# Two-layer feature crossing in split fp32: layer 1's copy of x comes to PSUM by DMA and ScalarE, the last sums move to VectorE, and the prologue is reordered

## The chip, the cores and the metric

The kernel runs on one core of one Trainium2 chip. The metric is the device time of one execution in microseconds (us), as the median of several runs.

## The reference

The input x has 512 samples of 32 fields by 64 elements. Each of two layers multiplies every row of its hidden tensor with every field of x, element by element, and mixes the products with a weight matrix. The hidden half of layer 0's output feeds layer 1.

```python
hidden = x                                      # (512, 32, 64)
for i, (w, b) in enumerate([(w0, b0), (w1, b1)]):
    z = einsum('bhd,bfd->bhfd', hidden, x).reshape(B, H * F, D)
    y = relu(einsum('bcd,oc->bod', z, w) + b[None, :, None])   # 128 outputs
    if i == 0: hidden, direct = y[:, :64], y[:, 64:]
    else:      direct = y
    finals.append(direct)
out = concatenate(finals, axis=1).sum(-1)       # (512, 192)
```

## The kernel before

The columns are the 512 x 64 = 32768 pairs of sample and element. They are cut into 64 blocks of 512 columns; one block fills one PSUM bank. `iteration(b)` is written once for each engine, and each engine runs its own list in order; only semaphores tie the lists together. Blocks 3 to 50 are six trips of a loop whose body is eight blocks (`blocks`, L115); the blocks ahead and behind are written out.

TensorE multiplies in a reduced fp32 form (fp32r). To keep full precision each operand is split into a high part (ScalarE copies it to fp32r) and a low part (VectorE or GpSimd subtracts), and high x high, high x low and low x high are summed. Some tiles (`whole`, L563) are multiplied as plain fp32 instead.

In steady state `iteration(b)` works on layer 1 of block b, on the matmuls of layer 0 of block b+2 and on the squares (products of x with shifted x) for block b+3:

- **SyncE** issues all steady DMAs in one queue: `copy_y0` (L208) waits for `relu0(b+2)` and copies the hidden rows `y0r` to 128 partitions as `hid8` (4 DMAs); `load` (L177) brings x for the squares (5 DMAs, waits for `s_sql`); once in four blocks `load_xq` and `copy_xs` (L187, L196) bring x for four blocks, split, into the ring `xs`.
- **TensorE** (L583): `broadcast` (L532) multiplies a 0/1 matrix `pick` with `xs`, which puts 8 fields, each on 16 partitions, into the PSUM buffer `xb`; four such matmuls a block, one ahead of each product. Then come `high_terms`, `whole`, `high_a`, `low_terms` for unit pair 0/1, `layer0` of block b+2 (which ends in `rest_terms`, L497, for the 17th shift), `low_a`, and the same for pair 2/3.
- **VectorE** (L483): `form` (L466) multiplies `xb` with `hid8` into `zb` (PSUM, even units) or `za` (SBUF, odd units); `low_b` (L478) subtracts, twice a pair.
- **ScalarE** (L395): `high_b` twice, `high_a`, the eight `sum1` of block b-1 (relu and row sums of layer 1, 64 columns each, straight from PSUM), two `square_high`, `high_b` twice, `high_a`, `relu0`, the eight `sum0`; `xq_high` once in four blocks, ahead of `relu0`.
- **GpSimd** (L300): `low_a(b-1,3)`, `square(b+3)`, `low_a(b,1)`, `square_low(b+3)`; once in four blocks `rest` and once `xq_low`, 1024 elements each.

The waits that close the loops: `sum1(b-1)` waits for TensorE's last `low_a` of block b-1 (L368), `layer0(b+2)` waits for all `sum1` of block b-1 because it reuses that PSUM bank (L522), `relu0(b+2)` waits for `rest_terms`, and `form(b, 0)` waits for `hid8` and `xb`. Before the first block the weights are summed, split and put in place, on ScalarE and VectorE; `w1` is split behind `relu0(0)` (L416).

Of the kernel before, what the change touches and what calls it, by code (L numbers as in the profile page):

```python
# [7 lines left out]
ALU = mybir.AluOpType  # L8
ACT = mybir.ActivationFunctionType

# [11 lines left out]
XS_RING = 2 * GROUP  # L22
# [14 lines left out]
def cin_kernel(nc: bass.Bass, x_rows, w0_near, w0_far, w1_tiles, b0, b1, out):  # L37
# [7 lines left out]
    with ctx:  # L45
# [20 lines left out]

        xq, xm = sb("xq", [P, 2, C]), sb("xm", [P, 2, C])
        xqh, xql = sb("xqh", [P, 2, C], F32R), sb("xql", [P, 2, C], F32R)  # L70
        xs = sb("xs", [P, XS_RING, C], F32R)
# [20 lines left out]
        picks = hid8[:, 1, 0]  # L92

        s_w0_in, s_wr_in, s_w1_in, s_b_in = sem("s_w0_in"), sem("s_wr_in"), sem("s_w1_in"), sem("s_b_in")
        s_zeros, s_ones, s_warm_zero = sem("s_zeros"), sem("s_ones"), sem("s_warm_zero")
        s_w0_sum, s_w0_high, s_w0_low = sem("s_w0_sum"), sem("s_w0_high"), sem("s_w0_low")
        s_wr_sum, s_wr_high, s_wr_low, s_wr_put = sem("s_wr_sum"), sem("s_wr_high"), sem("s_wr_low"), sem("s_wr_put")
        s_w1_high, s_w1_low, s_w1_whole = sem("s_w1_high"), sem("s_w1_low"), sem("s_w1_whole")
        s_pick0, s_pick1, s_pick = sem("s_pick0"), sem("s_pick1"), sem("s_pick")
# [37 lines left out]
        def xs_landed(n, past):  # L137
            return 32 * (n // XS_RING + 1) + 4 * past
# [26 lines left out]
        def _(sp):  # L165
# [21 lines left out]
            def load_xq(g, past):  # L187
                if g >= 1:
                    sp.wait_ge(s_xql, GROUP * g + past)
                for c in range(2):  # L190
                    cols = bass.ds((GROUP * g + 2 * c) * C + C * past, 2 * C)
                    rows = bass.AP(x_rows.tensor, x_rows.offset, [[N, F], [0, 2], [1, N]])
                    sp.dma_start(xq[2 * F * c:2 * F * (c + 1)], rows[:, :, cols]).then_inc(s_xq_in, 16)
                    sp.dma_start(xm[2 * F * c + 1:2 * F * (c + 1):2], x_rows[16:16 + F, cols]).then_inc(s_xq_in, 16)

            def copy_xs(g, past):  # L196

                if g < 1 or g == GROUPS - 1:
                    sp.wait_ge(s_xql, GROUP * (g + 1))
                if g >= 2:  # L200
                    sp.wait_ge(s_xb, UNITS * (GROUP * g - GROUP) + UNITS * past)
# [449 lines left out]
```

## Time and profile before

| | |
|---|---|
| median of 3 runs | 1062.67 us (1061.88 to 1062.87) |
| profiled execution, its time | 1063.27 us |
| its span, first to last instruction | 1061.5 us |
| busy share of TensorE / VectorE / ScalarE / GpSimd | 96% / 84% / 79% / 89% |
| DMA engines, mean busy share; moved | 62.5% on SyncE's queue; 173 GB/s |
| granted TensorE clock, mean | 0.984 of full |

The span is one execution taken by the hardware profiler; 1.8 us of its time lie around the span. An engine's busy share is the union of its instructions' times; PEld is the weight load, which overlaps the matmuls. In the rows, "[x <-engine]" or "| x <-..." is idle time of the engine just before an instruction and what ended it; "<-issue" is time in which the engine waited for nothing that the profile shows. A matmul row's own duration overlaps the next one, so the chain's shares are the ones to read for TensorE.

### The profile page before, as it was taken

The page shows a single profiled execution, that of the slowest core. Times are in us where ns is not written, and L with a number is a line of the kernel's source. Part 1 is how long each engine was busy: PE and PEld are TensorE (multiplying, and loading weights), DVE is VectorE, ACT ScalarE, POOL GpSimd, SP SyncE. Part 2 cuts the span into 40 slices and gives each one's busy share as a digit, 9 for nine tenths or more (in the row PEclk, how much of TensorE's full clock was granted, in tenths as well). Part 3 has the DMA queues.
Part 4 walks back from the last instruction along what each step waited for, and adds up shares of the span by engine and source line. Part 5 has one row for each costly group of instructions (what it writes and reads, how often), then busy time and mean ns, then how long its engine had stood idle before and what let it go on. Part 6 is the DMA issues. An engine that isn't in the chain of part 4 may idle for free.

```text
span 1061.5 us, 15669 instructions
## 1 busy us (share of the span) xinstructions
PE 1018.5 (96%) x3904; PEld 735.5 (69%) x3904; DVE 889.7 (84%) x531; ACT 836.6 (79%) x2644; POOL 947.0 (89%) x290
## 2 busy tenths in 40 slices
PE   4399999999999999999999999999999999999998
PEld 1166777767777677776777777776777777777775
DVE  4578898879889789888889789887988988988986
ACT  1468888878888789787888788887888888878875
POOL 2479999989999899998999999998999999998842
PEclk8699999999999999999999999999999999999999
DMA  7857756758476486846749566575857747674430
GB/s 203 238 147 226 187 166 177 192 150 228 140 202 191 114 223 178 206 135 183 202 131 242 166 166 184 167 193 155 213 149 199 201 131 206 179 194 127 116 85 10
DMA packets 94329, 183.16 MB, mean 173 GB/s; under 512 B 11704, under 2 KB 13048, under 8 KB 94136
## 3 DMA queue, kind: packets, MB, share of 16 engines
q1 hardware_dynamic: 93480, 181.48, 62.5%
q10 hardware_dynamic: 784, 1.05, 0.4%
q14 instruction: 53, 0.43, 0.1%
q8 instruction: 12, 0.20, 0.1%
HBM read 98.17 MB, written 0.39 MB: 93 GB/s over the span
## 4 chain that ended last, share of the span: by engine, by line
PE 83%; issue 5%; ACT 3%; SPq 3%; POOL 2%; DMA 2%; DVE 1%; ACTq 0%; POOLq 0%; DVEq 0%
PE y L552 19%; PE y L566 18%; PE y L526 10%; PE y L573 10%; PE y L559 10%; PE y L529 5%; PE y L579 5%; PE xb L539 5%; PE y L501 1%; ACT y1r L365 1%; DMA za<-w_far 1%; POOL al L294 1%; ACT unused L357 1%; DMA rot<-x_rows 1%; SPq L175 1%
## 5 line engine op out<-in xcount | busy, mean ns | idle before, releaser
L476 DVE TENSOR_TENSOR zb<-xb,hid 128x2048 f32<-128x2048 f32 x128 | 294.4, 2300 | 100.0 <-PE xb L539 90.4
L294 POOL TENSOR_TENSOR al<-za,ah 128x1024 fp32r<-128x1024 f32 x128 | 307.9, 2405 | 45.0 <-ACT ah L379 45.0
L481 DVE TENSOR_TENSOR bl<-zb,bh 128x1024 fp32r<-128x1024 f32 x256 | 301.0, 1218 | 36.0 <-ACT bh L373 31.3
L290 POOL TENSOR_TENSOR sql<-rot,sqh 128x2048 fp32r<-128x2048 f32 x61 | 283.6, 4649 | 20.4 <-ACT sqh L343 19.8
L285 POOL TENSOR_TENSOR rot<-x,rot 128x2048 f32<-128x2048 f32 x62 | 286.6, 4623 | 14.7 <-DMA rot<-x_rows 14.7
L476 DVE TENSOR_TENSOR za<-xb,hid 128x2048 f32<-128x2048 f32 x128 | 292.0, 2281 | 0.0
L373 ACT ACTIVATE bh<-zb 128x1024 fp32r<-128x1024 f32 x256 | 250.0, 1038 | 35.3 <-DVE zb L476 16.1
L566 PE MATMUL y<-za,w1n 128*128 128x512 f32 x512 | 240.9, 593 | 0.0
L552 PE MATMUL y<-bh,w1h 128*128 128x512 f32 x512 | 201.9, 394 | 4.0 <-ACT bh L373 4.0
L552 PE MATMUL y<-bh,w1l 128*128 128x512 f32 x512 | 201.6, 394 | 0.0
L365 ACT ACTIVATE y1r<-y,bias 128x64 f32<-128x64 f32 x512 | 152.3, 322 | 33.5 <-PE y L579 33.5
L379 ACT ACTIVATE ah<-za 128x1024 fp32r<-128x1024 f32 x128 | 138.3, 1081 | 21.4 <-DVE za L476 11.5
L573 PE MATMUL y<-ah,w1h 128*128 128x512 f32 x256 | 150.6, 588 | 0.0
L566 PEld LDWEIGHTS y<-za,w1n 128*128 128x128 f32 x512 | 96.9, 189 | 72.6 <-issue 61.8
L559 PE MATMUL y<-bl,w1h 128*128 128x512 f32 x512 | 137.8, 391 | 0.0
L343 ACT ACTIVATE sqh<-rot 128x1024 fp32r<-128x1024 f32 x122 | 124.1, 1085 | 12.6 <-POOL rot L285 12.6
L357 ACT ACTIVATE unused<-y0r 128x64 f32<-128x64 f32 x512 | 123.6, 242 | 6.3
L552 PEld LDWEIGHTS y<-bh,w1h 128*128 128x128 f32 x512 | 96.7, 189 | 28.3 <-issue 6.8
L539 PE MATMUL xb<-xs,pick 128*128 128x512 f32 x256 | 100.7, 394 | 14.5 <-DVE zb L476 14.5
L552 PEld LDWEIGHTS y<-bh,w1l 128*128 128x128 f32 x512 | 96.7, 189 | 20.7
L559 PEld LDWEIGHTS y<-bl,w1h 128*128 128x128 f32 x512 | 96.1, 188 | 21.3
L365 ACT ACTIVATION_READ_ACCUMULATOR y1r<-y,bias (+1 forms) x512 | 110.1, 215 | 0.0
(44 smaller groups left out, 1098.7 us busy)
## 6 DMA issues: line engine op xcount, KB each, us to landing
rot<-x_rows SPq DMA_DIRECT2D x256, 256.0 KB, 4.0
hid<-y0r SPq DMA_DIRECT2D x256, 256.0 KB, 4.3
x<-x_rows SPq DMA_DIRECT2D x64, 256.0 KB, 4.1
xs<-xqh SPq DMA_DIRECT2D x32, 256.0 KB, 5.8
xs<-xql SPq DMA_DIRECT2D x32, 256.0 KB, 6.8
xq<-x_rows SPq DMA_DIRECT2D x30, 256.0 KB, 4.5
xm<-x_rows SPq DMA_DIRECT2D x30, 128.0 KB, 4.9
za<-w_tiles SPq DMA_DIRECT2D x1, 1024.0 KB, 7.3
```

Source lines behind the costliest of these rows:

```text
L285: nc.gpsimd.tensor_tensor(rot[:, m % 2], x4[:, m % 2, :].unsqueeze(1).broadcast_to([P, 4, C]), rot[:, m % 2], ALU.mult).then_inc(s_sq, 1)
L290: nc.gpsimd.tensor_tensor(sql[:, m % 2], rot[:, m % 2], sqh[:, m % 2], ALU.subtract).then_inc(s_sql, 1)
L294: nc.gpsimd.tensor_tensor(al[:, v // 2], za[:, v // 2, 2:4], ah[:, v // 2], ALU.subtract).then_inc(s_al, 1)
L365: nc.scalar.activation(y1r[:, cols], y1_of(b)[:, cols], ACT.Relu, bias=bias1[:, :], accum_out=sums1[:, bass.ds(b * SB + i + SB * past, 1)] ...
L373: nc.scalar.activation(bh[:, v // 2, k], zb[:, k], ACT.Copy).then_inc(s_bh, 1)
L476: nc.vector.tensor_tensor(to, fields, hid8[:, b % 2], ALU.mult).then_inc(s_m, 1)
L481: nc.vector.tensor_tensor(bl[:, v // 2, k], zb[:, k], bh[:, v // 2, k], ALU.subtract).then_inc(s_bl, 1)
L539: nc.tensor.matmul(xb[:, v % 2], pick[:, v, :], xs[:, b % XS_RING, :], start=True, stop=True).then_inc(s_xb, 1)
L552: nc.tensor.matmul(y1_of(b), w[:, k, :], bh[:, v // 2, q, :], start=(v, q) == (0, 0) and w is w1h, stop=False)
L559: last = nc.tensor.matmul(y1_of(b), w1h[:, SPLIT_TILES.index((v, q)), :], bl[:, v // 2, q, :], start=False, stop=False)
L566: nc.tensor.matmul(y1_of(b), w1n[:, WHOLE_TILES.index((v, q)), :], za[:, v // 2, q, :], start=False, stop=False)
L573: nc.tensor.matmul(y1_of(b), w[:, SPLIT_TILES.index((v, q)), :], ah[:, v // 2, q - 2, :], start=False, stop=False)
```

## The change

- x for layer 1 is no longer spread by TensorE. `load_fields` loads it from memory in the spread form, four DMAs of 256 KB a block, into `xbs` (SBUF, two blocks deep). ScalarE's `fields` copies two units at a time (128x1024) into `xb` in PSUM, twice a block. `broadcast`, `pick`, `xs` and their set-up are gone. `form` waits once a pair.
- `sum1` was eight ScalarE activations with sums. Now ScalarE does one `relu1` of 128x512 to SBUF, and VectorE one `tensor_reduce` of it (`sum1`), between `form(b, 3)` and `low_b` of the next block. `layer0` waits for `relu1`.
- The 17th-shift terms are held 128x512 for four blocks (`xa`, `eo`, `rl`) instead of 128x1024, with two forms of `wr`; two DMAs of 128 KB a group take the place of four of 256 KB, and `load_rest` loads four of 128 KB.
- Prologue: `w0b` is loaded from ScalarE's queue; block 0's fields and `w1` are loaded ahead of block 1's squares; `w1` is split before the first block's relu; `wr` is put in place by eight small DMAs instead of four; block 2's load is issued behind `copy_y0(0)`; and `rest_high` stands behind `relu0` and `sum0` in the list instead of ahead.

```diff
+        xbs = sb("xbs", [P, 2, UNITS, C])
+        xa, xm = sb("xa", [P, C]), sb("xm", [P, C])
+        rl, eo = sb("rl", [P, C], F32R), sb("eo", [P, 2, 2, C], F32R)
...
+            def load_fields(n, past):
+                if n >= 2:
+                    sp.wait_ge(s_xb, fields_done(n - 2, 1, past))
+                for v in range(UNITS):
+                    rows = bass.AP(x_rows.tensor, x_rows.offset + G * v * N, [[0, H], [N, G], [1, N]])
+                    sp.dma_start(xbs[:, n % 2, v, :], rows[:, :, cols_of(n, past)]).then_inc(s_xbs_in[n % 2], 16)
...
+                for to, row in ((xa, 0), (xm, 16)):
+                    rows = bass.AP(x_rows.tensor, x_rows.offset + row * N, [[N, F], [C, 2], [1, N - C]])
+                    for i in range(2):
+                        sp.dma_start(to[2 * F * i:2 * F * (i + 1), :], rows[:, :, cols_of(GROUP * g + 2 * i, past)]
+                                     ).then_inc(s_xa_in, 16)
...
+                for i in range(2):
+                    sp.dma_start(eo[2 * F * (1 - i):2 * F * (2 - i), g % 2, i, :].bitcast(F32),
+                                 rl[2 * F * i:2 * F * (i + 1), :].bitcast(F32)).then_inc(s_eo_in[2 * (g % 2) + i], 16)
...
             load(0, 0)
-            sp.dma_start(w0b, w0_far[0:512, :].rearrange("(j p) o -> p j o", p=P)).then_inc(s_w0_in, 16)
             for raw, w in ((ra, w0_near), (rb, w0_far)):
                 rows = bass.AP(w.tensor, w.offset + 512 * P, [[0, KK], [P, F], [1, P]])
                 sp.dma_start(raw, rows).then_inc(s_wr_in, 16)
             sp.dma_start(bias0[:, :], b0).then_inc(s_b_in, 16)
             sp.dma_start(bias1[:, :], b1).then_inc(s_b_in, 16)
+            load_fields(0, 0)
+            sp.dma_start(za[:, 0].rearrange("p k c -> p (k c)"), w1_tiles).then_inc(s_w1_in, 16)
             load(1, 0)
-            sp.dma_start(za[:, 0].rearrange("p k c -> p (k c)"), w1_tiles).then_inc(s_w1_in, 16)
             def put_wr():
                 sp.wait_ge(s_zeros, 1)
@@ -232,52 +236,50 @@
                 sp.wait_ge(s_wr_low, 1)
-                for half in range(2):
-                    for first, w in ((1, wr_high), (F + 1, wr_low)):
-                        row = 2 * F * half + first
-                        sp.dma_start(wr[row:2 * F * half + first + F - 1:2, :].bitcast(F32),
-                                     w[0:16, :].bitcast(F32)).then_inc(s_wr_put, 16)
+                for k in range(2):
+                    for half in range(2):
+                        for first, w in ((k, wr_high), (F + k, wr_low)):
+                            row = 2 * F * half + first
+                            sp.dma_start(wr[row:row + F - 1:2, k, :].bitcast(F32),
+                                         w[0:16, :].bitcast(F32)).then_inc(s_wr_put[k], 16)
             put_wr()
-            copy_xs(0, 0)
-            load_xq(1, 0)
+            copy_rest(0, 0)
+            load_rest(1, 0)
+            load_fields(1, 0)
...
+                if 2 <= b + 2 <= LAST:
+                    load_fields(b + 2, past)
                 if b % GROUP == 0 and 2 <= b // GROUP + 2 < GROUPS:
-                    load_xq(b // GROUP + 2, past)
+                    load_rest(b // GROUP + 2, past)
                 if b % GROUP == 0 and 1 <= b // GROUP + 1 < GROUPS:
-                    copy_xs(b // GROUP + 1, past)
+                    copy_rest(b // GROUP + 1, past)
                 if 0 <= n <= LAST:
                     copy_y0(n, past)
-                if 2 <= m + 2 <= LAST and b >= -SQ_AHEAD:
+                if n == 0:
+                    load(2, 0)
+                if 3 <= m + 2 <= LAST:
                     load(m + 2, past)
...
+            act.dma_start(w0b, w0_far[0:512, :].rearrange("(j p) o -> p j o", p=P)).then_inc(s_w0_in, 16)
...
+                if g >= 2:
+                    act.wait_ge(s_y0, GROUP * (g - 1) + past)
+                nc.scalar.activation(eo[:, g % 2], xa[:, :].unsqueeze(1).broadcast_to([P, 2, C]),
+                                     ACT.Copy).then_inc(s_rh, GROUP)
+            def fields(b, pair, past):
+                if pair == 0:
+                    act.wait_ge(s_xbs_in[b % 2], landed(UNITS, b, past))
+                if 2 * b + pair >= 1:
+                    act.wait_ge(s_m, m_done(b, 2 * pair - 1, past))
+                nc.scalar.activation(xb[:, :], xbs[:, b % 2, 2 * pair:2 * pair + 2], ACT.Copy).then_inc(s_xb, 1)
...
-            def sum1(b, i, past):
+            def relu1(b, past):
                 act.wait_ge(s_a_used, a_done(b, 3, past))
-                cols = slice(i * D, (i + 1) * D)
-                nc.scalar.activation(y1r[:, cols], y1_of(b)[:, cols], ACT.Relu, bias=bias1[:, :],
-                                     accum_out=sums1[:, bass.ds(b * SB + i + SB * past, 1)]).then_inc(s_sum1, 1)
+                if b >= 1:
+                    act.wait_ge(s_sum1, b + past)
+                nc.scalar.activation(y1r[:, :], y1_of(b), ACT.Relu, bias=bias1[:, :]).then_inc(s_relu1, 1)
...
+            act.wait_ge(s_wr_sum, 1)
+            nc.scalar.activation(wr_high[:, :], rs[:, :], ACT.Copy).then_inc(s_wr_high, 1)
+            rest_high(0, 0)
+            act.wait_ge(s_w1_in, 16)
+            for k in range(0, NS, 2):
+                v, q = SPLIT_TILES[k]
+                nc.scalar.activation(w1h[:, k:k + 2], w1raw[:, v, q:q + 2], ACT.Copy).then_inc(s_w1_high, 1)
             act.wait_ge(s_w0_sum, 1)
             nc.scalar.activation(w0h[:, :, :], w0s[:, :, :], ACT.Copy).then_inc(s_w0_high, 1)
-            act.wait_ge(s_wr_sum, 1)
-            nc.scalar.activation(wr_high[:, :], rs[:, :], ACT.Copy).then_inc(s_wr_high, 1)
-            def split_w1():
-                act.wait_ge(s_w1_in, 16)
-                for k in range(0, NS, 2):
-                    v, q = SPLIT_TILES[k]
-                    nc.scalar.activation(w1h[:, k:k + 2], w1raw[:, v, q:q + 2], ACT.Copy).then_inc(s_w1_high, 1)
             def iteration(b, past):
                 n, m = b + AHEAD, b + SQ_AHEAD
                 if b >= 0:
                     high_b(b, 0, 0, past)
                     high_b(b, 0, 1, past)
+                    fields(b, 1, past)
                     high_a(b, 1, past)
                 if b >= 1:
-                    for i in range(SB):
-                        sum1(b - 1, i, past)
+                    relu1(b - 1, past)
                 if NATIVE0 <= m <= LAST:
                     square_high(m, 0, past)
                     square_high(m, 1, past)
                 if b >= 0:
                     high_b(b, 2, 0, past)
                     high_b(b, 2, 1, past)
+                if 0 <= b + 1 <= LAST:
+                    fields(b + 1, 0, past)
+                if b >= 0:
                     high_a(b, 3, past)
-                if b % GROUP == 2 and 1 <= b // GROUP + 2 < GROUPS:
-                    xq_high(b // GROUP + 2, past)
                 if 0 <= n <= LAST:
                     relu0(n, past)
-                    if n == 0:
-                        split_w1()
                     for i in range(SB):
                         sum0(n, i, past)
+                if b % GROUP == 2 and 1 <= b // GROUP + 2 < GROUPS:
+                    rest_high(b // GROUP + 2, past)
             blocks(act, iteration)
-            for i in range(SB):
-                sum1(LAST, i, 0)
+            relu1(LAST, 0)
...
-            dve.wait_ge(s_w0_high, 1)
-            nc.vector.tensor_tensor(w0l[:, :, :], w0s[:, :, :], w0h[:, :, :], ALU.subtract).then_inc(s_w0_low, 1)
...
+            dve.wait_ge(s_w0_high, 1)
+            nc.vector.tensor_tensor(w0l[:, :, :], w0s[:, :, :], w0h[:, :, :], ALU.subtract).then_inc(s_w0_low, 1)
...
-                dve.wait_ge(s_xb, m_done(b, v, past))
+                if v % 2 == 0:
+                    dve.wait_ge(s_xb, fields_done(b, v // 2, past))
...
+            def sum1(b, past):
+                dve.wait_ge(s_relu1, b + 1 + past)
+                nc.vector.tensor_reduce(sums1[:, bass.ds(b * SB + SB * past, SB)],
+                                        y1r[:, :].rearrange("p (s d) -> p s d", d=D), AX_X,
+                                        ALU.add).then_inc(s_sum1, 1)
             def iteration(b, past):
                 if b < 0:
                     return
                 for v in (0, 2):
                     form(b, v, past)
                     form(b, v + 1, past)
+                    if v == 2 and b >= 1:
+                        sum1(b - 1, past)
                     low_b(b, v, 0, past)
                     low_b(b, v, 1, past)
             blocks(dve, iteration)
+            sum1(LAST, 0)
...
-                pe.wait_ge(s_sum1, SB * (n - 2) + SB * past)
+                pe.wait_ge(s_relu1, n - 2 + past)
...
-            def broadcast(b, v, past):
-                if (b, v) == (0, 0):
-                    pe.wait_ge(s_pick, 1)
-                if v == 0:
-                    pe.wait_ge(s_xs_in[b % XS_RING // 2], xs_landed(b, past))
-                if UNITS * b + v >= 2:
-                    pe.wait_ge(s_m, m_done(b, v - 2, past))
-                nc.tensor.matmul(xb[:, v % 2], pick[:, v, :], xs[:, b % XS_RING, :], start=True, stop=True).then_inc(s_xb, 1)
...
-                    broadcast(b, 2, past)
                     high_terms(b, 0, past)
-                    broadcast(b, 3, past)
...
```

## Rows read from the trace of the kernel before

**Rows 1.** The page: busy time of the engines, and the chain that ended last.
```profile
PE 1018.5 (96%) x3904; PEld 735.5 (69%) x3904; DVE 889.7 (84%) x531; ACT 836.6 (79%) x2644; POOL 947.0 (89%) x290
...
PE y L552 19%; PE y L566 18%; PE y L526 10%; PE y L573 10%; PE y L559 10%; PE y L529 5%; PE y L579 5%; PE xb L539 5%; PE y L501 1%; ACT y1r L365 1%; DMA za<-w_far 1%; POOL al L294 1%; ACT unused L357 1%; DMA rot<-x_rows 1%; SPq L175 1%
```

**Rows 2.** The chain in order of time, from block 4 on: start us, us, what.
```profile
120.18 0.23 PE xb L539
120.41 1.84 PE y L552 x8
...
135.99 1.83 PE y L552 x8
```

**Rows 3.** All groups of instructions, shapes apart (columns: busy us, mean ns | idle before).
```profile
L294 POOL TENSOR_TENSOR al<-za,ah 128x1024 fp32r<-128x1024 f32 x128 | 307.9, 2405 | 45.0 <-ACT ah L379 45.0
L481 DVE TENSOR_TENSOR bl<-zb,bh 128x1024 fp32r<-128x1024 f32 x256 | 301.0, 1218 | 36.0 <-ACT bh L373 31.3
L476 DVE TENSOR_TENSOR zb<-xb,hid 128x2048 f32<-128x2048 f32 x128 | 294.4, 2300 | 100.0 <-PE xb L539 90.4 <-DMA hid<-y0r 2.4
L476 DVE TENSOR_TENSOR za<-xb,hid 128x2048 f32<-128x2048 f32 x128 | 292.0, 2281 | 0.0
...
L373 ACT ACTIVATE bh<-zb 128x1024 fp32r<-128x1024 f32 x256 | 250.0, 1038 | 35.3 <-DVE zb L476 16.1 <-PE y L559 13.8 <-DVE za L476 3.2
...
L365 ACT ACTIVATE y1r<-y,bias 128x64 f32<-128x64 f32 x512 | 152.3, 322 | 33.5 <-PE y L579 33.5
...
L379 ACT ACTIVATE ah<-za 128x1024 fp32r<-128x1024 f32 x128 | 138.3, 1081 | 21.4 <-DVE za L476 11.5 <-issue 9.9
...
L343 ACT ACTIVATE sqh<-rot 128x1024 fp32r<-128x1024 f32 x122 | 124.1, 1085 | 12.6 <-POOL rot L285 12.6
L357 ACT ACTIVATE unused<-y0r 128x64 f32<-128x64 f32 x512 | 123.6, 242 | 6.3
...
L352 ACT ACTIVATE y0r<-y,bias 128x512 f32<-128x512 f32 x64 | 44.3, 692 | 79.6 <-PE y L501 73.8 <-issue 3.0 <-DMA hid<-y0r 2.8
...
L393 ACT ACTIVATE w1h<-za 128x256 fp32r<-128x256 f32 x6 | 1.9, 403 | 0.0
```

**Rows 4.** GpSimd's timeline, one block without rest work: start us, us, engine, line.
```profile
119.35 4.59 POOL L285 TENSOR_TENSOR rot<-x,rot 128x2048 f32<-128x2048 f32 x1
...
133.24 4.64 POOL L285 TENSOR_TENSOR rot<-x,rot 128x2048 f32<-128x2048 f32 x1
```

**Rows 5.** The chain at the third of five loop branches.
```profile
477.88 3.33 issue
...
488.75 2.10 PE y L526 x8
```

**Rows 6.** Prologue timeline, VectorE beside GpSimd.
```profile
18.04 2.59 POOL L280 TENSOR_TENSOR xql<-xq,xqh 128x1024 fp32r<-128x1024 f32 x1 [1.30 <-ACT xqh L336]
18.35 2.43 DVE L444 TENSOR_TENSOR rs<-za 128x128 f32<-128x128 f32 x1
20.70 0.68 DVE L446 TENSOR_TENSOR w0l<-w0s,w0h 128x512 fp32r<-128x512 f32 x1
```

**Rows 7.** The page, part 3 and 6: DMA queue and issues, us to landing.
```profile
q1 hardware_dynamic: 93480, 181.48, 62.5%
...
x<-x_rows SPq DMA_DIRECT2D x64, 256.0 KB, 4.1
```

**Rows 8.** Prologue timeline up to the first layer-1 matmul, and block 2's square.
```profile
37.59 1.06 ACT L336 ACTIVATE xqh<-xq 128x1024 fp32r<-128x1024 f32 x1 [16.47 <-POOL xq L276]
...
46.99 2.30 DVE L476 TENSOR_TENSOR zb<-xb,hid 128x2048 f32<-128x2048 f32 x1
...
50.49 0.76 PE L552 MATMUL y<-bh,w1h 128*128 128x512 f32 x1 [0.35 <-ACT bh L373]
...
86.83 4.59 POOL L285 TENSOR_TENSOR rot<-x,rot 128x2048 f32<-128x2048 f32 x1 [1.81 <-DMA rot<-x_rows]
```

**Rows 9.** The timeline of the tail: block 61 starts on TensorE.
```profile
1016.02 0.39 PE L539 MATMUL xb<-xs,pick 128*128 128x512 f32 x1
```

More of the change, by code:

```diff
@@ L9 @@
 ACT = mybir.ActivationFunctionType
+AX_X = mybir.AxisListType.X
 P = 128
@@ L21 @@
 GROUP = 4
-XS_RING = 2 * GROUP
 SPLIT_TILES = tuple((v, q) for v in (0, 2) for q in range(QUARTERS)) + tuple((v, q) for v in (1, 3) for q in (2, 3))
@@ L103, in cin_kernel @@
         s_hid_in = [sem("s_hid_in0"), sem("s_hid_in1")]
-        s_xq_in = sem("s_xq_in")
-        s_xs_in = [sem(f"s_xs_in{i}") for i in range(XS_RING // 2)]
+        s_xbs_in = [sem("s_xbs_in0"), sem("s_xbs_in1")]
+        s_xa_in = sem("s_xa_in")
+        s_eo_in = [sem(f"s_eo_in{i}") for i in range(4)]
         s_first_squares = sem("s_first_squares")
         s_sq, s_sqh, s_sql = sem("s_sq"), sem("s_sqh"), sem("s_sql")
-        s_rest, s_xqh, s_xql = sem("s_rest"), sem("s_xqh"), sem("s_xql")
-        s_y0, s_relu0, s_sum0, s_sum1 = sem("s_y0"), sem("s_relu0"), sem("s_sum0"), sem("s_sum1")
+        s_rest, s_rh, s_rl = sem("s_rest"), sem("s_rh"), sem("s_rl")
+        s_y0, s_relu0, s_sum0 = sem("s_y0"), sem("s_relu0"), sem("s_sum0")
+        s_relu1, s_sum1 = sem("s_relu1"), sem("s_sum1")
         s_xb, s_m = sem("s_xb"), sem("s_m")
@@ L185, in load @@
                     load_rot(n, j, past, s_first_rot_in if n == 0 and j < 2 else s_rot_in[n % 2])
-            def load_xq(g, past):
-                if g >= 1:
[L189 to L194, printed above, removed]
@@ L196, in copy_xs @@
-            def copy_xs(g, past):
-                if g < 1 or g == GROUPS - 1:
-                    sp.wait_ge(s_xql, GROUP * (g + 1))
-                if g >= 2:
-                    sp.wait_ge(s_xb, UNITS * (GROUP * g - GROUP) + UNITS * past)
-                for c in range(2):
-                    first = (GROUP * g + 2 * c) % XS_RING
-                    for part, half in ((xqh, c), (xql, 1 - c)):
-                        sp.dma_start(xs[2 * F * half:2 * F * (half + 1), first:first + 2].bitcast(F32),
-                                     part[2 * F * c:2 * F * (c + 1)].bitcast(F32)).then_inc(s_xs_in[first // 2], 16)
+            def load_fields(n, past):
[4 more added lines that the diff above has]
+                    sp.dma_start(xbs[:, n % 2, v, :], rows[:, :, cols_of(n, past)]).then_inc(s_xbs_in[n % 2], 16)
@@ L497, in rest_terms @@
             def rest_terms(n, past):
-                if n == 0:
-                    pe.wait_ge(s_wr_put, 64)
-                pe.wait_ge(s_xs_in[n % XS_RING // 2], xs_landed(n, past))
-                nc.tensor.matmul(y0_of(n), wr[:, :], xs[:, n % XS_RING, :], start=False, stop=True).then_inc(s_y0, 1)
+                if n < 2:
+                    pe.wait_ge(s_wr_put[n], 64)
+                pe.wait_ge(s_eo_in[n % 8 // 2], eo_landed(n, past))
+                nc.tensor.matmul(y0_of(n), wr[:, n % 2, :], eo[:, n // GROUP % 2, n % GROUP // 2, :],
+                                 start=False, stop=True).then_inc(s_y0, 1)
             def layer0_native(n):
```

78 lines of the change are left out of this document (29 added, 49 removed).

## The prediction

> **What bounds the kernel now.** I read the page first: TensorE is busy 96% of the span, and nearly the whole chain that ended last runs over TensorE's lines; the four `broadcast` matmuls (L539) alone are 5% of it [rows 1]. The chain in order of time shows the steady state: from block 4 on the same `high_terms` group starts every 135.99 - 120.41 = 15.58 us with nothing but matmuls between [rows 2]. A block is 53 matmuls at 0.229 us plus 8 at 0.43 us (the plain fp32 ones); a broadcast is one slot of 0.23 us [rows 2].
>
> Then I read the groups, for how far behind the others are [rows 3]. Per block of 15.58 us, from the busy column divided by 64 (squares by 62 and 61):
> - VectorE: (294.4 + 292.0 + 301.0)/64 = 13.87 us. Its idle time is mostly 90.4 us of waiting for `xb`.
> - ScalarE: bh 3.91, ah 2.16, sqh 2.03, `sum1` 2.38, `sum0` 1.93, y0r 0.69, and `xq_high` 1.1/4 = 0.27: 13.4 us.
> - GpSimd: one block without rest work takes 133.24 - 119.35 = 13.89 us back to back [rows 4]; two 1024-element rest operations of about 2.4 us in four blocks add 1.2: 15.1 us.
>
> So TensorE sets the pace and GpSimd is only 0.5 us behind. At five loop branches ScalarE stands still for 3.3 us; the chain there leaves TensorE and comes back at `layer0`, which waited for `sum1` [rows 5].
>
> I cut the span at two points of TensorE's timeline: block 4 starts at 120.2 [rows 2], block 61 at 1016.0 [rows 9]. Between them are 57 blocks: 57 x 15.58 = 888.1 of 895.8 us, so the five branches cost 7.7, or 1.5 each. Behind block 61 lie 45.5 us.
>
> **Change 1: broadcasts off TensorE.** Four slots of 0.229 us go: 15.58 - 0.92 = 14.66 us a block. All of it is on the path, as long as the other engines keep 14.66:
> - ScalarE loses `sum1` (2.38), gains `relu1` (0.69, as y0r) and two `fields` of 128x1024 from SBUF to PSUM. No row has that form. The nearest are PSUM to SBUF, 0.98 busy, and SBUF to SBUF, 1.08; the dearest per element is w1h, 0.403 for 256, or 1.6 for 1024 [rows 3]. I take 1.08, since the source is SBUF: 13.4 - 2.38 + 0.69 + 2.16 = 13.9 us. By the dear end it is 14.9, 0.25 us above TensorE's pace.
> - VectorE gains a `tensor_reduce` of 128x512, which no row shows. From below it is bounded by half of `low_b`'s 128x1024, 0.61; from above, were it to wait behind GpSimd, by 0.6 plus one 2048-element GpSimd operation, 5.3. I take 0.6: 13.87 + 0.6 = 14.5 us.
> - GpSimd: rest operations shrink to 512 elements. From 4.59 for 2048 and 2.40 for 1024 elements the slope gives about 1.25 [rows 3, 4]: 13.89 + 2 x 1.25/4 = 14.5 us.
>
> All four engines then lie within 0.8 us. What lies around this in order: I placed one block, with T the start of TensorE's block b. `rest_terms` ends at T+8.4; then ScalarE runs relu0, sum0, `high_b(b+1,0)`, `fields(b+1,1)`, `high_a`, and gets to `relu1(b)` at T+15.2, where `layer0` needs it at T+20.1. `high_b(b+1,0)` is ready 2 us ahead of its matmuls, `high_b(b,2)` 4 us. `fields` waits for VectorE's two products; behind it in ScalarE's list wait `high_a` and so GpSimd's `low_a`, needed 5 us later. The copy runs while VectorE does the two `low_b` (2.4 us), so VectorE doesn't wait for it; without that cover each copy would cost VectorE 1.1 us, and VectorE at 16.7 would be the bound. GpSimd is late by up to 2.4 us after rest operations and wins back 0.15 a block; ScalarE's slack ahead of relu0 (1.5 us) and the 4 us at `low_a` take this up. I add 2 us in all for GpSimd.
>
> **Branches.** ScalarE again stands 3.3 us, and a shorter second stop. `high_b(b+1,0)` then comes 1 us after TensorE could use it, and `high_a` another 1 us: I take 2 us for each of five branches instead of 1.5, bounds 0 and 3.5.
>
> **DMAs.** Fields add 4 x 64 x 0.262 = 67 MB; the rest traffic falls from about 29 to 13 MB. 181 MB took 62.5% of the queues' time [rows 7]; 219 MB takes 76% of the same span, 81% of the new one. SyncE issues 14.5 DMAs a block for 11, at about 0.65 us: 9.4 us of 14.66. `load_fields(b+2)` waits for `fields(b,1)`; behind it queue `copy_y0` (not due before T+9.3) and `load`. Fields have 20 us from issue to use against 4.1 for an x load. I cost all this at nothing; were the cover gone, a field load costs its 4 us a block.
>
> **Change 2: the prologue.** Before, `relu0(0)` stood behind a `xq_high` that had waited 16.5 us for its DMA and ended at 38.65; `hid8` was issued then, and `w1` was split behind it; the first product started at 46.99, the first layer-1 matmul at 50.49 [rows 8]. After: the SyncE queue holds block 0's fields, `w1`, block 1's load (10 DMAs), then eight instead of four small `wr` DMAs (2.5 us more), two copies, eight loads (5 us), and only then `copy_y0(0)`. `w1` is split by 30 us. I get y0(0) at 28, `copy_y0(0)` issued 31 to 34, landed 37, first layer-1 matmul at 40.5: 10 us earlier. From there to block 4 the chain went over load, square and `low_a` on GpSimd: block 2's `square` started at 86.83, waiting for its DMA [rows 8], and block 4 33.4 us later. After, SyncE's queue and 5.3 MB of loads from y0(2) at 52 put that square at about 74; two GpSimd rounds with half the rest work take 2 x 15.1 + 0.7 = 31: block 4 at 105, bounds 101 (TensorE alone) and 113 (only the 7 us of the `w1` split gone).
>
> **Tail.** VectorE sets it: 6.85 us a half block. It starts the last two blocks 2 us sooner relative to TensorE, one final relu and reduce take 1.3 instead of 2.4 us, and two reduces are added: 43.4 instead of 45.5.
>
> **Sum.** 105 + 57 x 14.66 (835.6) + 10 + 2 + 43.4 = 996.0 us of span, against 1061.5. With the 1.8 us around it, 997.8 beside the profiled run's 1063.3; the median of the runs shown lies 0.6 lower: 997.
>
> **Rivals.**
> 1. *The engines don't interleave as placed* (0.25). Each wait between four engines that are all 93 to 100% full costs some tenths: at 15.0 us a block, 57 x 0.34 = 19 us more: 1016; at 15.2, 1028. For it: before, at 0.5 us of slack, GpSimd was the chain up to 120 us. Against: every chain I placed has 1.5 us or more.
> 2. *The branch stops go* (0.12). Only ScalarE stops there, and of the engines that aren't TensorE it has by far the most instructions, 2644 [rows 1]; the change takes eight activations and their eight sum reads out of a block. If its body then no longer needs a fetch: 997 - 10 = 987, less with a faster prologue. The Trainium skill ("Runtime: NRT & Kernel Launch", Instruction fetch mechanics) says that a branch to a page outside the two held forces a fetch by DMA; the stop on ScalarE alone agrees. By that page's 512 instructions an engine, I estimate that ScalarE's body falls from over to under, without certainty that the first page is still held.
> 3. *The reduce waits for GpSimd, slower than before* (0.05). VectorE's rs of 128x128 took 2.43 us beside a GpSimd operation, ending when that ended, while w0l with four times the elements took 0.68 alone [rows 6]. If the reduce in SBUF does the same, it waits half a GpSimd operation, about 1.9 us: VectorE at 13.87 + 0.6 + 1.9 = 16.4, so 105 + 57 x 16.4 + 47 = 1087. It decides from 1.7 us of reduce and wait (15.58 - 13.87). Against: rs and w0s have both inputs in SBUF; zb, za and bl have one there, and keep 2.30, 2.28 and 1.22 beside a GpSimd that never rests. The Trainium skill ("SBUF — State Buffer", Who interferes with whom) says that a `tensor_reduce` never contends for the shared port on trn2; by it this rival is nothing.
> 4. *Fields are slow* (0.03): 81% of 14.66 us is 11.9 us of DMA time a block, some 3.5 of it for fields (1.05 of 3.6 MB). At twice that the engines are full at 15.4 us: 57 x 0.74 = 42 us more, 1039. Against: x, each row of which goes to four partitions, lands as fast as anything, 4.1 us [rows 7].
>
> The rest, 0.55, is my forecast, 985 to 1006 by itself. The range reaches from 982 (part of rival 2) to 1026 (most of rival 1). This kernel's runs agree within 0.1%, so 0.2%, 2.1 us, can be told from no change. Faster 0.93: forecast, rivals 1 and 2 and part of 4; same 0.01; slower 0.06.
>
> **What would show it.** `high_terms` every 14.66 us with matmuls alone between; VectorE's products waiting for ScalarE's xb copy little; the reduce at about 0.6 us; the xb copy at 1.0 to 1.1; GpSimd above 95% busy; block 4 at 105; five stops on ScalarE. A longer block with ah or al ahead of TensorE's waits is rival 1; a reduce of 2 us or more is rival 3. I'd be most wrong if two engines waited for each other once a block in an order that I did not see.

## The result, and the profile after

| | before | after |
|---|---|---|
| median (range), 4 runs each on one chip | 1062.28 us (1060.77 to 1062.87) | 995.61 us (993.65 to 997.01) |
| span of the profiled execution | 1061.5 us | 992.8 us |
| busy TensorE / VectorE / ScalarE / GpSimd | 96 / 84 / 79 / 89% | 96 / 92 / 84 / 92% |

The ratio is 0.9373 (95%: 0.9355 to 0.9391): faster by 66.7 us, within 1.4 us of the 997 forecast. The page of the changed kernel, busy time and the chain by line, answers to [rows 1]:

```profile
PE 956.9 (96%) x3648; PEld 687.2 (69%) x3648; DVE 915.5 (92%) x594; ACT 831.8 (84%) x1811; POOL 908.7 (92%) x287
...
PE y L559 21%; PE y L573 19%; PE y L542 11%; PE y L580 10%; PE y L566 10%; PE y L545 5%; PE y L586 5%; DMA rot<-x_rows 2%; PE y L516 1%; POOL rot L287 1%; ACT unused L368 1%; POOL al L296 1%; ACT bh L383 1%; DMA eo<-rl 1%; DVE zb L482 1%
```

TensorE is as full as before and the chain that ended last still runs over TensorE's lines. What changed is the period, the time from one block to the next. The chain in order of time (start us, us, what), block 4, the second branch and block 61, against [rows 2]:

```profile
107.38 1.83 PE y L559 x8
...
122.03 1.83 PE y L559 x8
...
326.43 2.31 issue
...
950.46 1.83 PE y L559 x8
```

122.03 - 107.38 = 14.65, then 14.66 block after block. With the same cuts as in the forecast (the start of block 4 is here that of its first `high_terms`):

| stretch | before | forecast | after |
|---|---|---|---|
| up to block 4 | 120.2 | 105 | 107.4 |
| 57 blocks | 888.1 (15.58) | 835.6 (14.66) | 835.6 (14.66) |
| five branches | 7.7 | 10 | 7.5 |
| GpSimd's lateness | | 2 | 0 |
| behind block 61's start | 45.5 | 43.4 | 42.3 |
| span | 1061.5 | 996.0 | 992.8 |

So 52.5 of the 68.7 us came from the blocks, 12.8 from ahead of block 4, 3.2 from the tail and 0.2 from the branches. The groups, shapes apart (busy us, mean ns | idle before), against [rows 3]:

```profile
L296 POOL TENSOR_TENSOR al<-za,ah 128x1024 fp32r<-128x1024 f32 x128 | 306.9, 2397 | 41.0 <-ACT ah L389 41.0
...
L482 DVE TENSOR_TENSOR zb<-xb,hid 128x2048 f32<-128x2048 f32 x128 | 294.3, 2300 | 20.9 <-DMA hid<-y0r 7.8
...
L347 ACT ACTIVATE xb<-xbs 128x1024 f32<-128x1024 f32 x128 | 131.0, 1024 | 4.5 <-DVE za L482 3.7
...
L354 ACT ACTIVATE sqh<-rot 128x1024 fp32r<-128x1024 f32 x122 | 122.5, 1053 | 49.0 <-POOL rot L287 48.5
...
L376 ACT ACTIVATE y1r<-y,bias 128x512 f32<-128x512 f32 x64 | 43.1, 673 | 4.0 <-PE y L586 4.0
L491 DVE TENSOR_REDUCE sums<-y1r 128x512 f32 x48 | 32.5, 676 | 0.0
...
L278 POOL TENSOR_TENSOR xa<-xa,xm 128x512 f32<-128x512 f32 x16 | 22.1, 1381 | 23.8 <-DMA xm<-x_rows 23.8
L282 POOL TENSOR_TENSOR rl<-xa,eo 128x512 fp32r<-128x512 f32 x16 | 20.8, 1301 | 2.7 <-ACT eo L339 2.7
```

The two prices that no row of the kernel before showed are there now: the copy from SBUF to PSUM takes 1.02 us and the reduce 0.68, which the GpSimd running beside it does not lengthen. VectorE's 90.4 us of waiting for `xb` is gone. ScalarE's `sqh` waits 48.5 us for GpSimd: that is GpSimd's lateness, and it doesn't reach TensorE. The DMA part of the page, against [rows 7]:

```profile
q1 hardware_dynamic: 128344, 231.86, 83.4%
...
xbs<-x_rows SPq DMA_DIRECT2D x256, 256.0 KB, 5.0
```

Three moments of the prologue, from the timelines of ScalarE, VectorE and GpSimd, against [rows 8]:

```profile
28.39 0.69 ACT L363 ACTIVATE y0r<-y,bias 128x512 f32<-128x512 f32 x1 [5.44 <-PE y L516]
...
37.53 2.30 DVE L482 TENSOR_TENSOR zb<-xb,hid 128x2048 f32<-128x2048 f32 x1 [6.58 <-DMA hid<-y0r]
...
76.27 4.62 POOL L287 TENSOR_TENSOR rot<-x,rot 128x2048 f32<-128x2048 f32 x1 [2.24 <-DMA rot<-x_rows]
```

`relu0(0)` is 10.2 us earlier, the first product 9.5, block 2's square 10.6, and block 4 then 12.8.

### The profile page after: what moved, and what is told of

It reads as the page before. It is cut to its first block, busy times and chain, and to the rows that moved or that the text cites. A ratio compares the mean times of both kernels' runs of the same rounds, so it can differ in the third digit from the quotient of the medians.

```text
span 992.8 us, 14653 instructions
## 1 busy us (share of the span) xinstructions
PE 956.9 (96%) x3648; PEld 687.2 (69%) x3648; DVE 915.5 (92%) x594; ACT 831.8 (84%) x1811; POOL 908.7 (92%) x287
## 3 DMA queue, kind: packets, MB, share of 16 engines
q1 hardware_dynamic: 128344, 231.86, 83.4%
q10 hardware_dynamic: 1376, 1.05, 0.4%
## 4 chain that ended last, share of the span: by engine, by line
PE 83%; ACT 3%; POOL 3%; DMA 3%; issue 3%; SPq 2%; DVE 2%; ACTq 0%; POOLq 0%; DVEq 0%
PE y L559 21%; PE y L573 19%; PE y L542 11%; PE y L580 10%; PE y L566 10%; PE y L545 5%; PE y L586 5%; DMA rot<-x_rows 2%; PE y L516 1%; POOL rot L287 1%; ACT unused L368 1%; POOL al L296 1%; ACT bh L383 1%; DMA eo<-rl 1%; DVE zb L482 1%
## 5 line engine op out<-in xcount | busy, mean ns | idle before, releaser
L383 ACT ACTIVATE bh<-zb 128x1024 fp32r<-128x1024 f32 x256 | 246.3, 1013 | 24.4 <-PE y L566 12.6
L354 ACT ACTIVATE sqh<-rot 128x1024 fp32r<-128x1024 f32 x122 | 122.5, 1053 | 49.0 <-POOL rot L287 48.5
L389 ACT ACTIVATE ah<-za 128x1024 fp32r<-128x1024 f32 x128 | 134.8, 1053 | 0.2 <-DVE za L482 0.2
L347 ACT ACTIVATE xb<-xbs 128x1024 f32<-128x1024 f32 x128 | 131.0, 1024 | 4.5 <-DVE za L482 3.7
L580 PE MATMUL y<-ah,w1l 128*128 128x512 f32 x256 | 100.6, 393 | 0.0
L368 ACT ACTIVATION_READ_ACCUMULATOR unused<-y0r (+1 forms) x512 | 95.8, 187 | 0.0
```

What stands on the lines that cost most here:

```text
L368: nc.scalar.activation(unused[:, cols], y0r[:, cols], ACT.Copy, accum_out=sums0[:, bass.ds(n * SB + i + SB * past, 1)]).then_inc(s_sum0, 1)
L383: nc.scalar.activation(bh[:, v // 2, k], zb[:, k], ACT.Copy).then_inc(s_bh, 1)
L389: nc.scalar.activation(ah[:, v // 2], za[:, v // 2, 2:4], ACT.Copy).then_inc(s_ah, 1)
L580: nc.tensor.matmul(y1_of(b), w[:, SPLIT_TILES.index((v, q)), :], ah[:, v // 2, q - 2, :], start=False, stop=False)
```

## The experiments

All ratios are to the kernel before; the changed kernel's own is 0.9373 (0.9355 to 0.9391).

### 1. Are TensorE's slots the 52 us? The four slots given back

```diff
+                    if q % 2:
+                        nc.tensor.matmul(y1_of(b), nil[:, :], bh[:, v // 2, q, :], start=False, stop=False)
```

> The changed kernel with four matmuls of 512 columns a block added (zero weights, added into layer 1's sums, one after every second tile of the high terms), in place of the four broadcasts that the change took out. It adds to the computation terms that are zero. Theory (TensorE sets the pace before and after, and what the change gave is the 0.92 us of its four slots a block): blocks of 15.58 us again, so 57 x 0.92 = 52 us in the steady part and some 3 in the prologue and the tail: 1048 to 1052 us. Rival (another engine, ScalarE or GpSimd, is already at the bound in the changed kernel, and hides part of the added work): less than 40 us over the changed kernel, under 1036.

Measured: 1050.3 us (1048.2 to 1053.3), ratio 0.9891 (0.9869 to 0.9913). The chain of this kernel, `whole` of three successive blocks:

```profile
925.86 1.72 PE y L579 x4
...
941.44 1.72 PE y L579 x4
...
957.05 1.72 PE y L579 x4
```

15.58 and 15.61 us a block: the pace of before, with all the rest of the change in place. The slots are worth 54.7 us. What is left of the gain, 12 us, is the prologue and the tail.

### 2. Did the sums have to leave ScalarE? Given back to it

```diff
-                    relu1(b - 1, past)
+                    for i in range(SB):
+                        sum1(b - 1, i, past)
```

(`sum1` being that of the kernel before, and VectorE's reduce gone.)

> The changed kernel with layer 1's relu and its eight sums given back to eight ScalarE instructions a block (0.30 us each, 2.38 together, for the one relu of 0.67 us), and no sum on VectorE. Theory (the sums had to leave ScalarE to make room for the copies of x): ScalarE, 831.8 us busy or 13.0 a block, comes to 14.7 of work a block with the waits between its instructions not counted, over TensorE's 14.66: 15 to 15.6 us a block, 1012 to 1050 us. Rival (ScalarE has room for both, and moving the sums was not needed): within 5 us of the changed kernel, 991 to 1001.

Measured: 1003.9 us (1001.0 to 1004.9), ratio 0.9448 (0.943 to 0.9467): 8 us more than the changed kernel, under the theory's 16 to 54 and above the rival's 5, so neither was right. The chain by engine of this kernel's page, then ScalarE's timeline over a block with rest work:

```profile
ACT 45%; PE 23%; issue 17%; POOL 7%; DMA 3%; SPq 2%; ACTq 2%; DVE 0%; POOLq 0%; DVEq 0%
```

```profile
254.51 1.92 ACT L383 ACTIVATE bh<-zb 128x1024 fp32r<-128x1024 f32 x2
...
269.85 1.91 ACT L383 ACTIVATE bh<-zb 128x1024 fp32r<-128x1024 f32 x2
```

ScalarE is now the larger part of the chain, but runs a block in 15.34 us with rest work and 14.38 without (from 240.22 to 254.60 in the chain): 14.63 on average (58.51 us for the four blocks from 345.52 to 404.03), level with TensorE's 14.66. It is busy 929.9 us, 14.5 a block, and the waits that I had added on top are hardly there. Much of what it loses is the stop at each branch, which it can't win back: a loop trip takes 448.15 - 328.45 = 119.70 us between stops, against 445.17 - 326.43 = 118.74 in the changed kernel, about 5 us in five trips. The rest I have not placed. So the move of the sums bought room, and the room is worth 8 us.

### 3. The sums moved in the kernel before

> The kernel before with one part of the change alone: layer 1's relu as one ScalarE instruction and its eight sums by one VectorE reduction of 0.68 us. Theory (TensorE sets its 15.58 us a block, so 1.7 us of ScalarE's work a block gives nothing but some of the tail and of the stops at branches): 0 to 4 us less, 1058 to 1063 us. Rival 1 (ScalarE's load costs the kernel before something in each block): more than 10 us less. Rival 2 (the reduction holds VectorE's next form, and that TensorE): slower, 1070 or more.

The edit is the change's `relu1` and reduce put into the kernel before. Measured: 1061.6 us (1059.7 to 1062.5), ratio 0.9992 (0.9983 to 1.0002): nothing that can be told from no change, as the theory has it. Work taken from an engine that sets nothing is worth nothing, until the pace of the one that does falls below it (experiment 2).

### 4. How near is GpSimd? 0.63 us a block added

```diff
+                    nc.gpsimd.tensor_tensor(extra[:, 0], xa[:, :], xm[:, :], ALU.mult).then_inc(s_extra0, GROUP)
...
+                    nc.gpsimd.tensor_tensor(extra[:, 1], xa[:, :], eo[:, g % 2, 0, :], ALU.subtract).then_inc(s_extra1, GROUP)
```

> The changed kernel with one more GpSimd product of 128x512 and one more difference of 128x512 for each group of four blocks, from group 1 on, into a tile that nobody reads: 1.29 + 1.26 us by four blocks, 0.63 us a block. Theory (GpSimd, with 4.63 x 2 + 2.41 x 2 + 0.65 = 14.73 us of work a block as its trace has it against TensorE's 14.66, is already level with TensorE; its lateness is held off by ScalarE's 49 us of waits and not by spare time): 15.2 to 15.35 us a block, so 0.55 to 0.7 us by 57 blocks, 1022 to 1036 us. Rival (GpSimd has 0.5 us or more spare a block): under 1005 us.

Measured: 1016.4 us (1016.1 to 1016.5), ratio 0.9569 (0.9553 to 0.9585): 20.8 us, between the two. GpSimd's timeline in that run, the same `low_a` four blocks apart and two operations between:

```profile
115.01 2.46 POOL L306 TENSOR_TENSOR al<-za,ah 128x1024 fp32r<-128x1024 f32 x1
...
145.19 1.31 POOL L283 TENSOR_TENSOR extra<-xa,xm 128x512 f32<-128x512 f32 x1
146.46 1.30 POOL L284 TENSOR_TENSOR xa<-xa,xm 128x512 f32<-128x512 f32 x1
...
175.56 2.42 POOL L306 TENSOR_TENSOR al<-za,ah 128x1024 fp32r<-128x1024 f32 x1
```

60.55 us for four blocks, 15.14 each, without a gap. Each small operation advances 1.26 us, and two of the four are the added ones: without them GpSimd needs 15.14 - 0.63 = 14.51, as the prediction had it (14.5), and not the 14.73 that I expected here from a sum of durations. It has 0.15 us a block to spare. The 57 blocks would cost 57 x 0.48 = 27 us; the five stops, 7.5 us, are no longer paid beside that.

### 5. How near are the DMAs? Field transfers made twice

```diff
+                    if v < 3:
+                        sp.dma_start(xbt[:, n % 2, v, :], rows[:, :, cols_of(n, past)]).then_inc(s_xbs_in[n % 2], 16)
```

The second kernel has `v < 1` there. In both, ScalarE's copy waits for the added transfers too.

> The changed kernel with three of the four field transfers of each block made twice, the second copy into a tile that nobody reads, and waited for with the first: 0.75 MB more a block on 3.65 MB. The share of the load queue, 83.4% now, would come to 83.4 x 4.40 / 3.65 = 100.5%. Theory (the DMA engines hide the added transfers as long as their share is under 100%, and from there on each per cent shows): the time goes up by 0 to 5%, 995 to 1040 us, with the loads of x (rot) and the copies of y0 (hid) late. Rival (one field set has no margin either, transfers are already late in the changed kernel, so doubling them adds in proportion): 1100 us and more.

> The changed kernel with one of the four field transfers of each block made twice, the copy into a tile that nobody reads: 16.8 MB more on 233.5. Theory (the DMA engines move at most some 255 GB/s: the run with 50 MB more moved 283.8 MB in about 1125 us of activity, 252 GB/s; the changed kernel moves 233.5 in about 955, 244 GB/s, and has 4% spare): 250.3 MB at 252 GB/s is 993 us and 38 us of tail without transfers: 1025 to 1040 us. Rival (the rate has room until its share is 95% and over, and the run with three more was past it by far): under 1003 us.

Measured: three more, 1163.6 us (1141.4 to 1169.7), its fastest run 146 above the changed kernel's median; one more, four runs of 1004.5, 1008.2, 1023.2 and 1033.5 us, so 9 to 38 more, and 11 by the two fastest (ratio 0.9473, 0.9453 to 0.9493). Both are far less steady than any other kernel. The stretch from 120 to 940 us (the executions shown took 1023.2 us with one more and 1164.2 with three; the last three numbers are TensorE's granted clock, the DMA share and GB/s) in the kernel before:

```profile
120.00:940.00 820.00, 815.71 (x3182) 596.31 (x3181) 708.57 (x418) 681.78 (x2157) 789.22 (x235) 1.00 0.66 180
```

in the changed kernel:

```profile
120.00:940.00 820.00, 814.07 (x3160) 593.09 (x3159) 784.79 (x500) 722.91 (x1562) 806.28 (x250) 1.00 0.86 243
```

with one more field transfer:

```profile
120.00:940.00 820.00, 801.16 (x3076) 579.65 (x3075) 764.76 (x488) 702.22 (x1529) 786.16 (x244) 0.99 0.98 255
```

and with three more:

```profile
120.00:940.00 820.00, 733.69 (x2647) 509.80 (x2646) 658.19 (x419) 599.95 (x1304) 672.12 (x210) 0.95 1.00 251
```

Averaged over these 820 us the load stops at 251 to 255 GB/s, and the changed kernel stands at 243, with 0.86 of the engines' time: 5% from the end. That end belongs to the mix of transfers and is no fixed rate: one stretch of 25 us of the changed kernel moves more,

```profile
223.40:248.20 24.80, 24.80 (x99) 18.21 (x98) 24.49 (x17) 22.39 (x39) 24.80 (x8) 1.00 1.03 284
```

at a share of 1.03, so with the engines full, and the next 25 us 233 GB/s at 0.82. With three more, TensorE also waits so often that its clock falls to 0.95. My expectation for three more failed because I scaled the queue's share with the bytes (to 100.5%, so a few per cent); the rate decides instead: at some 252 GB/s, 283.8 MB alone take 1126 of the 1162 us of span. The estimate from that rate for one more, 1025 to 1040, holds one of the four runs, and its rival, under 1003, none; the two fastest runs lie 1.5 and 5 us above the rival's bound. So the last 5% are neither free nor paid in full. The Trainium skill ("DMA: Bandwidth & Descriptors", Specifications) gives the fabric into SBUF a ceiling of 435 GB/s; no stretch shown here comes near it, and the room that this load had is told by its own rate, not by that figure.

### 6. The prologue's order undone

The order of the prologue's transfers and splits, and the place of `rest_high`, set back to those of the kernel before.

> The changed kernel with the kernel before's order in the prologue (the second half of w0 by SyncE behind x of block 0, the fields of block 0 and w1 behind x of block 1, the load of block 2 behind the copies of y0, the w0 and rest splits ahead of the wr split on ScalarE, the w1 split behind the first relu, rest_high ahead of relu0 in a block). Theory (the order is worth what block 4's start moved, from 120.2 to 107.4 us, less the 4 to 5 us that the lighter picks and the shorter blocks ahead of it give): +7 to +10 us, 1002 to 1006. Rival (the start is set by GpSimd's five squares wherever they begin, and the order alone gives nothing): 994 to 998.

Measured: 1001.4 us (999.7 to 1005.3), ratio 0.9428 (0.9406 to 0.9451). The chain of this kernel at block 4:

```profile
113.99 1.83 PE y L561 x8
```

6.6 us later than 107.38, and the span is 6.0 longer: the order is worth about 6 us, a little under the theory's 7 to 10, and the rival, by which the order alone gives nothing, is ruled out. The other half of the 12.8 belongs to the rest of the change; no experiment took it apart.

### 7. The new order in the kernel before

> The kernel before with the prologue's order alone taken from the change (w0's second half by ScalarE's queue, w1 ahead of x of block 1, block 2's load ahead of block 3's, the wr split first and the w0 split last on ScalarE, the rest split behind the sums). Theory (the same order was worth 6 us of the changed kernel's time when taken back): 5 to 8 us less, 1054 to 1057 us. Rival (the pick tile and the larger rest of the kernel before, which hold GpSimd and ScalarE ahead of the first y0, keep the gain away): 0 to 2 us, 1060 to 1063.

> The kernel before with the new order of the prologue as in the run with it, but the rest split of every block inside the loop left where it was, ahead of relu0 (only the one of iteration -2 goes behind the sums). Theory (the prologue order gains 8.5 us of block 4's start, and the 9 us that the last run lost came from the stop at a branch: with the split behind the sums, the second stop falls between the two halves of the high part of b, and TensorE waits 2.4 us with half its work and restarts at 1.2 GHz): block 4 at 112, the old loop behind it, 1052 to 1056 us. Rival (something else of the new prologue, such as the later w0 split or the load order, slows the steady blocks): 1060 us or more.

Measured: 1071.4 us (1069.4 to 1074.5), ratio 1.0088 (1.0064 to 1.0113), and with the loop's own order untouched 1072.7 us (1072.4 to 1074.0), ratio 1.0099 (1.0085 to 1.0114). Both are slower, and of the ranges given only the second kernel's rival holds, though block 4 starts at 111.9 and 111.6, as I had expected. So my theory for the second kernel, that the place of the rest split in the loop was to blame, fell. The loop does lose the time, but its code is that of the kernel before. ScalarE's timeline at the third branch before:

```profile
481.39 1.94 ACT L373 ACTIVATE bh<-zb 128x1024 fp32r<-128x1024 f32 x2 [3.51 <-PE y L559]
485.20 1.06 ACT L379 ACTIVATE ah<-za 128x1024 fp32r<-128x1024 f32 x1 [1.87 <-issue]
```

and at the first one with the new prologue and the old loop:

```profile
220.00 1.03 ACT L375 ACTIVATE bh<-zb 128x1024 fp32r<-128x1024 f32 x1 [3.44 <-PE y L559]
223.75 1.02 ACT L375 ACTIVATE bh<-zb 128x1024 fp32r<-128x1024 f32 x1 [2.71 <-issue]
```

The second stop has come one instruction forward and is longer. It now lies between the two halves of `bh` that one `high_terms` needs. TensorE stands 2.4 us in the middle of it and runs the next nine matmuls at 1.2 GHz, the lower of its two levels (granted clock 0.50 of full from 225 to 228 us; the reduced ones take 0.43 us each for 0.23). In the first kernel the five branches cost 1025.5 (block 61) - 111.9 - 888.1 = 25.5 us, 5.1 each, against 7.7 before: 17.8 lost for 8.5 gained ahead of block 4. What shifted the stop I have not isolated. ScalarE's list ahead of the loop has one DMA issue more and another order; that the loop's position in its instruction stream matters would fit, and it was not tried alone. Two other kernels speak for more than one cause: in experiment 6, where the prologue's order and the place of `rest_high` went back, the one stop lasts 3.1 to 3.3 us instead of 2.3, and in experiment 3, where the loop lost the sums, one stop of 4.1 to 4.2 us stands in place of the two.

### 8. The branches taken out

```diff
-            for b in range(-SQ_AHEAD, FIRST):
-                iteration(b, 0)
-            with eng.Fori(0, TRIPS) as trip:
-                for b in range(FIRST, FIRST + BODY):
-                    iteration(b, trip * BODY)
-            for b in range(FIRST + BODY * TRIPS, NB):
+            for b in range(-SQ_AHEAD, NB):
                 iteration(b, 0)
```

> The changed kernel with its loop over 8-block bodies written out for all 64 blocks, with no branch. Theory (each of the five taken branches costs the 1.46 us that the 57 steady blocks take over 57 x 14.66): 5 x 1.46 = 7.3 us less, 987 to 989.5. Rival 1 (the stop at a branch only moves a wait that GpSimd or the load queue would have anyway): less than 3 us, 993 to 996. Rival 2 (instructions that come once each are fetched with stops of their own, straight code as long as this has more of them than the loop): no gain or slower, 996 to 1003.

Measured: 988.4 us (986.7 to 990.8), ratio 0.9302 (0.9283 to 0.9321): 7.2 us less than the changed kernel, the best of all kernels. Block 4 starts at 108.66, and 108.66 + 835.6 + 42.3 is the span, 986.6: between block 4 and 61 nothing is left beside 57 blocks. The Trainium skill ("Runtime: NRT & Kernel Launch", Instruction fetch mechanics) says that straight code is fetched ahead while it runs and that a branch to a page not held stops the engine; the trace agrees, 7.5 us at five branches and 0 without. The theory's 987 to 989.5 holds, and both rivals fall.

### 9. Transfers of the prologue moved, alone and with 8

```diff
-            load_fields(1, 0)
...
+                if b == 0:
+                    load(5, 0)
...
+                if n == 0:
+                    load_fields(1, 0)
```

> The changed kernel with two of the prologue's transfers moved in SyncE's order: the fields of block 1 behind the load of block 3 instead of ahead of the first copies of y0, and the load of block 5 ahead of the rest loads, the rest copies and y0's copies of iteration 0 instead of behind them. Theory (the copies of y0 took 8.4 us to land, at 37.5 us, because 1 MB of fields lay ahead of them; and the fifth square started at 76.3 us on the load of block 5, issued at 66 to 69): first layer-1 matmul 2 to 3 us earlier, fifth square 3 to 4 us earlier, block 4 at 103 to 105 instead of 107.4: 991 to 993 us. Rival (GpSimd's own chain of squares and differences from block 2 on, not a transfer, sets block 4): 995 to 996.

> The changed kernel with the loop written out and with the two transfers moved, both as in the single runs. Theory (the two gains lie in different stretches, the prologue and the five branches, and add): 988.4 less 3 to 4, 984 to 986 us. Rival (what the loads gain ahead of block 4 is lost again where GpSimd is late behind it, once the branch stops no longer let it catch up): 988 to 990.

Measured: 998.1 us (996.9 to 998.5), ratio 0.9393 (0.9379 to 0.9406), and with the loop written out 991.7 us (988.8 to 992.5), ratio 0.933 (0.9315 to 0.9344). That is 2.5 and 3.3 us worse than without the move. The intervals overlap a little with those without it, but the profiles show it too: block 4 starts 3.9 and 3.7 us later (111.26 for 107.38, 112.33 for 108.66). The first steps went as expected: the first layer-1 matmul starts at 39.08 for 41.17, and GpSimd's square 3.7 us earlier. The gain was lost behind them, where VectorE waits longer for `hid8`. VectorE's timeline, and GpSimd's, in the first of the two:

```profile
75.41 2.30 DVE L485 TENSOR_TENSOR zb<-xb,hid 128x2048 f32<-128x2048 f32 x1 [6.22 <-DMA hid<-y0r]
```

```profile
72.57 4.54 POOL L290 TENSOR_TENSOR rot<-x,rot 128x2048 f32<-128x2048 f32 x1
82.01 2.37 POOL L299 TENSOR_TENSOR al<-za,ah 128x1024 fp32r<-128x1024 f32 x1 [4.90 <-ACT ah L392]
```

In the changed kernel the same product starts at 71.81. The load put ahead of y0's copies made these late. Neither theory nor rival saw this: ahead of block 4 two engines wait for the same DMA queue, and each transfer brought forward delays the other's.

## Why the prediction was right, and where it was not

- **The four slots** (0.92 us a block): right, 14.66 as forecast, and experiment 1 gives the time back by giving the slots back.
- **The other engines keep 14.66**: right, with little room. GpSimd needs 14.51 (experiment 4). VectorE needs 14.33: in the tail, where nothing makes it wait, its pairs start at 965.00, 972.47 and 979.33, one with the reduce and one without; my 14.5 was a sum of durations. The copy was 1.02 (taken 1.08), the reduce 0.68 (0.6), the rest operations advance 1.26 (1.25, though the slope between 4.59 and 2.40 that I named gives 1.3). ScalarE is busy 13.0 us a block for my 13.9: its durations were shorter than taken and add up to 13.5, and they overlap by the rest.
- **Engines don't interleave** (rival 1): not seen. GpSimd's lateness shows in ScalarE's waits ahead of `sqh`, 46 times, and not at TensorE. The 2 us that I added for it are 0.
- **Branches**: mis-sized. I took 10 us with two stops on ScalarE at each branch; measured 7.5 with one. The timeline of the changed kernel at the second branch, against [rows 5]:

```profile
328.92 1.94 ACT L383 ACTIVATE bh<-zb 128x1024 fp32r<-128x1024 f32 x2 [2.50 <-PE y L566]
330.75 1.03 ACT L347 ACTIVATE xb<-xbs 128x1024 f32<-128x1024 f32 x1
331.69 1.06 ACT L389 ACTIVATE ah<-za 128x1024 fp32r<-128x1024 f32 x1
```

  Behind the first stop of 2.3 us (3.3 before) nothing stops again. Rival 2 had tied the stops to the length of ScalarE's list, and the runs speak against that. The kernel of experiment 2 has 2771 ScalarE instructions, more than the 2644 of the kernel before, and also a single stop of 2.3 to 2.4 us. Its timeline at the second branch:

```profile
331.00 1.94 ACT L383 ACTIVATE bh<-zb 128x1024 fp32r<-128x1024 f32 x2 [2.55 <-issue]
332.82 1.04 ACT L347 ACTIVATE xb<-xbs 128x1024 f32<-128x1024 f32 x1
333.77 1.06 ACT L389 ACTIVATE ah<-za 128x1024 fp32r<-128x1024 f32 x1
```

  So what took the second stop away stays open. The one that is left is worth 7 us (experiment 8).
- **DMAs cost nothing**: right by little, by a wrong sum, and so in part by luck. 181 + 67 - 16 is 232 MB, not the 219 that I wrote; moved on SyncE's queue were 231.9, in 83.4% of the engines' time for my 81%. At 243 GB/s of some 255 the cover held, and 17 MB more cost 9 to 38 us. Rival 4 had its price (42 us for twice the time of a field) far too low: three quarters of the field bytes again cost 146 us in the fastest run. Its 0.03 was too small a chance for a margin of 5%.
- **The reduce waits for GpSimd** (rival 3): not seen, 0.68 us throughout.
- **Prologue**: 2.4 us short. First layer-1 matmul 41.2 for 40.5, block 2's square 76.3 for 74, block 4 107.4 for 105: y0's copies took from 29.1 to 37.5 to land, with the fields and the rest loads ahead of them on the DMA engines, and the square waited again for its load.
- **Tail**: 42.3 for 43.4. The errors, +2.4 in the prologue and -2.5, -2 and -1.1 behind it, partly cancel: the span came out 3.2 us under the 996.0 forecast, and that it isn't 5.6 is luck.

## What to carry to other kernels

When the bound moves from one full engine to four nearly full ones, ask of each what it needs back to back (the distance between starts, not the sum of durations), and of the DMA engines how many GB/s they stand from the rate at which this mix of transfers stops; here the room left was 0.15 us on GpSimd and 5% on the DMA engines. Work moved off an engine that isn't the bound pays only once the bound has gone below it. Time a prologue edit in the kernel it is meant for, and look at the first loop branch too: nearly the same reorder won 6 us in one kernel and lost 9 in the other.

## What the runs showed of the hardware that I had not expected

- Where ScalarE stands behind a loop branch depends on more than the loop's code: the same body had a second stop of 1.9 us ahead of `ah` in one kernel and of 2.7 us between two `bh` in another that differs only ahead of the loop, 1.5 against 5.1 us of the chain a branch. Nor does the number of its instructions decide: 2771 went with one stop, 2644 with two.
- This mix of transfers, most of them 128 partitions with 2 KB rows, ends at 251 to 255 GB/s over 820 us, though single stretches of 25 us reach 284, and the busy share is a poor measure of the room: 0.86 at 243 GB/s, 0.98 at 255.
- A `tensor_reduce` of 128x512 in fp32 takes 0.68 us and an activation copy of 128x1024 fp32 from SBUF to PSUM 1.02, against 1.05 from SBUF to SBUF (`ah`, which also rounds to fp32r).
